# A two-layer Perceiver block on eight cores: order of the first weights and of the second scores, keys fetched by tile, more filler matmuls

## The diff under test

The first half of `ctx_r` is loaded ahead of the rest of `first` (wv, wo, bo), and the matmuls that use these weights stand behind the second quarter's weighing. The two one-column matmuls for the row constants move in front of the first scores. Five of six stores are waited for, then tile 0 of the first key group is fetched, the last store is issued, tile 0 of the second group fetched, and after the last store tile 1 of both. The second head's scores stand before the last group of `spread_queries`, and banks 6 and 7 change places. The number of fillers in seven places grows, in one it falls. On VectorE the addition to `xb` stands behind `copy_o0(1)` and the copy of `hid_t` ahead of the two instructions on `pair`.

```diff
-QUERY_BANKS = (3, 4, 5, 6, 7)
+QUERY_BANKS = (3, 4, 5, 7, 6)
-BUSY = {"loads": 9, "folded queries": 1, "first scores": 2, "second quarter": 1, "reading out": 1, "gates' rows": 3, "queries' rows": 3, "query parts": 4, "first exponentials": 3,
-        "soft mixture's rows": 5, "normalised heads": 2, "output's rows": 2, "self attention's rows": 4,
+BUSY = {"loads": 9, "folded queries": 1, "first scores": 1, "second quarter": 1, "one query part": 1, "later queries": 2, "queries turned": 1, "slots": 2, "reading out": 1, "gates' rows": 3, "queries' rows": 4, "query parts": 4, "first exponentials": 4,
+        "soft mixture's rows": 8, "normalised heads": 2, "output's rows": 2, "self attention's rows": 4,
@@ SyncE, the loads @@
+            sp.dma_start(ctx_r[:, 0:8, :], a["ctx_r"][:, 0:8, :]).then_inc(s["ctxr_in0"], 16)
             sp.dma_start(first[:, FIRST_NOW:], a["first"][:, FIRST_NOW:]).then_inc(s["firstb_in"], 16)
-            sp.dma_start(ctx_r[:, 0:8, :], a["ctx_r"][:, 0:8, :]).then_inc(s["ctxr_in0"], 16)
@@ SyncE, the keys @@
+            def bring(n, tile):
+                first_head, end = KEY_GROUPS[n]
+                heads, row = slice(first_head, end), TILE * tile
+                sp.dma_start(keys[row + DH:row + ROWS, heads, :],
+                             k_dram[tile, 0:2, :, heads].rearrange("p d h t -> (p d) h t").unsqueeze(1)
+                             .to_broadcast([REPEATED, PARTS, end - first_head, HALF])).then_inc(s[f"keys_in{n}"], 16)
+                sp.dma_start(keys[row:row + DH, heads, :], k_dram[tile, 2, :, heads]).then_inc(s[f"keys_in{n}"], 16)
+
+            sp.wait_ge(s["k_saved"], 16 * 5)
+            bring(0, 0)
             sp.wait_ge(s["k_low"], 4)
             save(1, 2)
+            bring(1, 0)
             sp.wait_ge(s["k_saved"], 16 * 2 * PARTS)
-            for n, (first_head, end) in enumerate(KEY_GROUPS):
-                heads = slice(first_head, end)
+            bring(0, 1)
+            bring(1, 1)
+            for n in range(2, len(KEY_GROUPS)):
                 for tile in range(2):
...
+                    bring(n, tile)
@@ ScalarE @@
+            act.wait_ge(s["pt0_psum"], 4)
+            act.activation(p0_t[:, 1536:2048], ps[:, 3, :], ACT.Copy).then_inc(s["pt0_late"], 1)
             act.wait_ge(s["fold_psum"], 3)
             act.activation(folds[:, 129:385], ps[:, 7, 129:385], ACT.Copy).then_inc(s["fold_ready"], 1)
-            act.wait_ge(s["pt0_psum"], 4)
-            act.activation(p0_t[:, 1536:2048], ps[:, 3, :], ACT.Copy).then_inc(s["pt0_late"], 1)
...
-            for n in range(4):
+            for n in range(3):
                 copy_queries(n)
             exponentials(0)
-            copy_queries(4)
+            copy_queries(3)
...
+                if i == 0:
+                    copy_queries(4)
@@ TensorE, the first cross attention @@
             keep_busy("first scores", 2)
+            pe.wait_ge(s["fold_ready"], 2)
+            mm(ps[:, 5, 0:1], xt, folds[:, 128:129], start=True, stop=True)
+            pe.wait_ge(s["fold_src"], 1)
+            mm(ps[:, 5, 1:2], ones[:, :], t2[:, 0:1], start=True, stop=True).then_inc(s["row_psum"], 1)
...
             transpose_first(2)
+            weigh_context(0)
+            transpose_first(3)
+            weigh_context(1)
             pe.wait_ge(s["firstb_in"], 16)
             pe.wait_ge(s["wob_ready"], 1)
             mm(ps[:, 7, 129:257], w["wv_t"], w["wo"], start=True, stop=True)
             mm(ps[:, 7, 257:385], ones[:, :], wob[:, :], start=True, stop=True).then_inc(s["fold_psum"], 1)
-            weigh_context(0)
-            transpose_first(3)
-            weigh_context(1)
             weigh_context(2)
@@ TensorE, the second cross attention @@
             transpose_rows(3)
+            keep_busy("queries turned", 4)
...
                         if i == 0:
+                            if r:
+                                keep_busy("one query part", 6)
                             pe.wait_ge(s["q_parts"], r + 1)
...
             spread_queries(0)
             spread_queries(1)
             scores(0)
-            for n in range(2, 5):
-                spread_queries(n)
+            spread_queries(2)
+            keep_busy("later queries", 6)
+            spread_queries(3)
+            keep_busy("later queries", 6)
             scores(1)
-            pe.wait_ge(s["queries_ready"], 4)
-            keep_busy("first exponentials", 6)
+            spread_queries(4)
+            pe.wait_ge(s["queries_ready"], 2)
+            keep_busy("first exponentials", 4)
@@ TensorE, the last layer @@
             transpose_rows(5)
+            keep_busy("slots", 3)
```

More of the change, by code:

```diff
@@ L663, in _ @@
             left_over(0)
-            dve.wait_ge(s["firstb_in"], 16)
-            link(dve.tensor_tensor(xb[:, :], x[0], w["bo_rows"], ALU.add))
             copy_p0(2)
@@ L674, in _ @@
             copy_o0(1)
+            dve.wait_ge(s["firstb_in"], 16)
+            link(dve.tensor_tensor(xb[:, :], x[0], w["bo_rows"], ALU.add))
             dve.wait_ge(s["fold_ready"], 3)
@@ L741, in _ @@
             low_part(3)
+            dve.wait_ge(s["ht_psum"], 2)
+            dve.tensor_copy(hid_t[:, 2:4, :].rearrange("p k n -> p (k n)"), ps[:, 7, 0:256]).then_inc(s["ht_ready"], 1)
             link(dve.tensor_reduce(pair, wts, AX_X, ALU.add))
@@ L744, in _ @@
             embedding_statistics(3)
-            dve.wait_ge(s["ht_psum"], 2)
-            dve.tensor_copy(hid_t[:, 2:4, :].rearrange("p k n -> p (k n)"), ps[:, 7, 0:256]).then_inc(s["ht_ready"], 1)
             dve.wait_ge(s["f0_psum"], 1)
@@ L1011, in _ @@
             transpose_first(0)
[L1012 to L1015, removed]
             keep_busy("second quarter", 6)
@@ L1125, in transpose_quarter @@
                 elif not before:
-                    pe.wait_ge(s["queries_ready"], {4: 2, 5: 3, 7: 5}[bank])
+                    pe.wait_ge(s["queries_ready"], {4: 2, 5: 3, 7: 4}[bank])
                 elif before[-1] in VIA_COPY:
@@ L1140, in weigh_values @@
                     pe.wait_ge(s["v_ready"], 2)
-                    pe.wait_ge(s["queries_ready"], 4)
+                    pe.wait_ge(s["queries_ready"], 5)
                 if half == 0 and g and VALUE_BANKS[g] == 6:
```

## The computation

```python
x = x + L0_xattn(layernorm(x), ctx, ctx, mask0, ...)     # one head, 128 queries, 2048 keys
x = x + L0_attn(layernorm(x), W_write, W_read, ...)      # decayed linear attention
x = x + L0_ffn(layernorm(x), ...)                        # 8 experts, top 2, gelu
x = x + L1_xattn(layernorm(x), ctx, ctx, group_prob, mask1, ...)
x = x + L1_attn(layernorm(x), W_qkv, b_qkv)              # causal self attention
x = x + L1_ffn(layernorm(x), ...)                        # soft mixture of 16 experts

def L1_xattn(query, key_in, value, group_prob, mask, ...):
    q, k, v = (split_heads(t @ w + b, 16) for t, w, b in ...)      # 16 heads of 8
    logits = einsum('bhqd,bhkd->bhqk', q, k) / sqrt(8) + (1 - mask) * -1e9
    attn = softmax(logits) * group_prob[:, None]
    out = einsum('bhqk,bhkd->bhqd', attn, v)
    return merge_heads(out) @ wo_k + wo_b
```

## Where the time went without the edit

| | |
|---|---|
| time, median of 3 runs | 154.63 us (154.52 to 155.92) |
| the profiled execution's own time | 154.15 us |
| its span, slowest core (core 2) | 152.3 us |
| spans of the 8 cores | 149.0 to 152.3 us |
| mean granted TensorE clock of the 8 cores | 0.956 to 0.977 |
| PE / DVE / ACT / POOL busy on core 2 | 89% / 74% / 60% / 36% |
| chain that ended last | PE 59%, DVE 16%, issue 9%, DMA 8% |

### Profiler output for the unedited kernel

How to read it: one execution, slowest core, us unless ns; L and a number is a source line. 1 busy time by engine, 2 the same in 40 slices (tenths; PEclk the granted TensorE clock), 3 DMA queues, 4 the chain that set the end, 5 groups by cost and what they waited for, 6 DMA issues and landing times.

```text
span 152.3 us, 2933 instructions; the slowest of 8 cores (149.0 to 152.3 us)
## 1 busy us (share of the span) xinstructions
PE 134.9 (89%) x1104; PEld 92.5 (61%) x1104; DVE 111.9 (74%) x251; ACT 91.5 (60%) x153; POOL 54.9 (36%) x66
## 2 busy tenths in 40 slices
PE   7899598778779987999999999995998759999994
PEld 7745394666547944566666666663756647455663
DVE  1358558997765879999999999996445357989751
ACT  3596454779127759798989898988223204945330
POOL 5500001100149264767766666666861010000000
PEclk9999999999975599999999999999999999999996
DMA  6799999862369999999300000007980000000000
GB/s 125 208 323 261 332 330 339 320 180 59 101 166 214 211 196 222 321 385 325 133 4 0 6 0 0 2 4 164 224 164 4 0 0 0 0 4 0 2 2 9
DMA packets 4863, 20.33 MB, mean 134 GB/s; under 512 B 832, under 2 KB 1344, under 8 KB 3872
## 3 DMA queue, kind: packets, MB, share of 16 engines
q1 hardware_dynamic: 4848, 20.13, 47.7%
HBM read 18.54 MB, written 1.59 MB: 132 GB/s over the span
## 4 chain that ended last, share of the span: by engine, by line
PE 59%; DVE 16%; issue 9%; DMA 8%; SPq 3%; ACT 2%; POOL 1%; POOLq 0%; DVEq 0%; ACTq 0%
PE ps L1133 18%; PE ps L1152 10%; DMA context<-in_ctx_r 8%; PE ps L1114 6%; PE ps L1248 4%; DVE lg L783 3%; PE ps L998 3%; PE ps L1095 2%; PE ps L1257 2%; PE ps L1268 2%; PE ps L1275 2%; SPq L251 2%; PE ps L1225 1%; PE ps L948 1%; PE ps L1161 1%
## 5 line engine op out<-in xcount | busy, mean ns | idle before, releaser
L360 POOL TENSOR_TENSOR weighted<-pc,g_t 128x512 f32<-128x512 f32 x30 | 37.9, 1282 | 21.4 <-ACT pc L474 21.4
L783 DVE CUSTOM_DVE_ANT_0 lg<-ps,mask 128x2048 f32<-128x2048 f32 x16 | 36.6, 2289 | 5.1 <-PE ps L1114 4.6
L465 ACT ACTIVATE lg<-lg,cols 128x2048 f32<-128x2048 f32 x16 | 32.0, 2003 | 8.6 <-DVE cols L783 8.5
L1133 PE MATMUL ps<-start,lg 128*128 128x128 f32 x256 | 35.8, 286 | 1.2 <-ACT lg L465 0.9
L1133 PEld LDWEIGHTS ps<-start,lg 128*128 128x128 f32 x256 | 28.7, 145 | 13.4 <-issue 7.9
L793 DVE TENSOR_TENSOR weighted<-ps,g_t 128x512 f32<-128x512 f32 x34 | 21.8, 683 | 2.2 <-PE ps L1133 2.2
L474 ACT ACTIVATE pc<-ps 128x512 f32<-128x512 f32 x30 | 16.2, 583 | 1.2 <-PE ps L1133 1.2
L948 PE MATMUL ps<-ones 128*128 128x128 f32 x92 | 15.9, 318 | 1.0 <-POOL ones L322 1.0
L1152 PE MATMUL ps<-weighted,v 128*32 128x256 f32 x256 | 16.7, 384 | 0.0
L320 POOL TENSOR_TENSOR rstd<-ve,minus_half 128x1 f32<-128x1 f32 x6 | 3.3, 553 | 33.1 <-DVE ve L571 33.1
L948 PEld LDWEIGHTS ps<-ones 128*128 128x128 f32 x92 | 14.1, 229 | 1.8 <-POOL ones L322 1.0
(11 more groups left out here) (234 smaller groups left out, 213.0 us busy)
## 6 DMA issues: line engine op xcount, KB each, us to landing
keys_space<-k_dram SPq DMA_DIRECT2D x6, 384.0 KB
early<-in_wu SPq DMA_DIRECT2D x1, 2048.0 KB, 17.9
context<-in_wg SPq DMA_DIRECT2D x1, 2048.0 KB, 23.5
keys_space<-in_bgu SPq DMA_DIRECT2D x2, 1024.0 KB, 10.9
k_dram<-saved SPq DMA_DIRECT2D x6, 256.0 KB, 4.6
context<-in_ctx_t SPq DMA_DIRECT2D x2, 512.0 KB, 6.3
early<-in_mask SPq DMA_DIRECT2D x4, 256.0 KB, 7.6
context<-in_ctx_r SPq DMA_DIRECT2D x2, 512.0 KB, 12.6
```

Source lines behind the costliest of these rows:

```text
L360: pool.tensor_tensor(weights[i // 2 % 2][:, 4 * q:4 * q + 4, i % 2, :], pc[:, n % COPIES, :].rearrange("p (c n) -> p c n", c=4), g_t[:, 4 ...
L465: act.activation(ring[i % 3], ring[i % 3], ACT.Exp, bias=mn[:, i % 3:i % 3 + 1], scale=-1.0, accum_out=den1[:, i:i + 1]).then_inc(s["exp_r ...
L783: dve.tensor_tensor_reduce(ring[i % 3], ps[:, 0:4, :].rearrange("p a n -> p (a n)"), mask1[:, :], 1.0, FAR, ALU.add, ALU.min, mn[:, i % 3: ...
L1133: ins = tp(ps[:, bank, n * 128:(n + 1) * 128], ring[i % 3][:, c * 128:(c + 1) * 128], ident)
```

## Expected

The prediction saw the change act on the wait for the context's rows and the start of the 16 heads: 0.2 + 0.3 + 0.7 + 0.8, about 2.0 us, plus some 0.2 us from last-layer fillers, gave 152.4 us (150.6 to 154.6).

## Timing with the edit

The kernel now needs 2.6% more time.

The changed kernel takes 157.92 us (157.17 to 158.43 us), against 154.57 us for the kernel before beside it. The ratio is 1.026 with a 95% interval of 1.018 to 1.034: slower by 2.6%.

The account below looks back on a forecast made before the run.

Parts of the forecast that it names:

- The longer filler runs cost little, as they stand in waits.: Fillers at the start of the 16 heads: the longer runs were claimed to cost little; no size was given.
- The second scores gain 0.7 us.: Second head's scores, which waited behind 3 us of query spreading: moved ahead of its last group, they gain 0.7 us.
- If the clock holds: First scores and first twelve transposes at full clock: some 1.5 us gained, chance about one half, so 0.8 us counted.
- I count 0.3 us: First keys' fetches: two going earlier bring the keys about 1.1 us sooner, counted as 0.3 us because of the queries.
- the case for slower: Start of the heads: held sixth store, clock falling anyway, fillers at half clock delaying scores about 1 us; 155.7 us.
- The first weights behind the context's rows, 0 to 0.3 us.: Wait before weighing: rows some 0.6 us sooner, folding matmuls then cost about 0.6 us; 0 to 0.3 us, summed as 0.2.
- The way to the other side, 155.7 us.: Strongest way to slower: sixth store held, clock falls, added fillers at half clock push scores back about 1 us.

## Review

### Why the prediction was wrong

I forecast 152.4 us, faster; it took 157.92 us. The main cause of the outcome is the five filler matmuls added between the first head's scores and the first transposes of the second cross attention. They were put there to hold the clock. On seven of eight cores the clock fell all the same: on two just ahead of the first scores, on five 0.3 to 2.3 us behind them. TensorE had no idle time in that stretch, and at half clock each filler delayed the second scores or the transposes by 0.5 us or more. Put alone into the kernel before, these five fillers lengthened the stretch from the first to the fourth head's scores from 11.50 to 15.77 us (median of 8 cores); on cores that were at half clock equally long, 10.2 us, it took 11.7 to 12.6 us without them (four cores) and 14.8 us with them (one core; the other seven, longer at half clock, 15.4 to 16.2), and 14.5 to 14.8 us in the whole changed kernel. Taken out of the changed kernel they shortened it from 14.77 to 13.13 us on the median core. On one chip, the changed kernel without them took 154.8 to 156.0 us, and with them and the keys fetched as before 156.2 to 158.4 us.

**"The longer filler runs cost little, as they stand in waits."** This is the step that failed. It held for the fillers in the last layer: the last 95.6 us are unchanged. It held nearly for those ahead of the query matmuls: on the slowest cores the last matmul before the first scores ends 3.93 us behind the start of the transpose of the normalised rows, where before it was 3.62, and the wait for the keys hides the 0.3 us. It did not hold behind the first scores. There TensorE's timeline of the kernel before has no wait to fill: query matmuls (L1095), the second scores (L1114, start 48.01), three fillers (L948) and the first transposes (start 50.41) stand back to back at half clock:

```profile
44.95 3.12 PE L1095 MATMUL ps<-q_split,spread 32*128 32x128 bf16 x36
...
48.98 1.65 PE L948 MATMUL ps<-ones 128*128 128x128 f32 x6
```

Counted from each start to the next, the fillers there take 4.2 us on the slowest core of the changed kernel (1.15 + 1.15 + 1.87) instead of 1.43, which is 2.7 us of the 3.8 us by which the first scores to the first transposes grew. The other 1.1 us are the query matmuls themselves: 36 in one run took 3.06 us, and in three groups of 12 they took 1.39 us each. One of the two cuts is made by fillers and one by the second scores, so about 3.3 us are the fillers' and 0.5 us the new order's.

**"The second scores gain 0.7 us."** It failed with that step. They came 6.04 us after the first on the slowest core, where before it was 4.03. The term was too large besides. With the fillers taken out they came 3.63 us after the first on the two cores that were at half clock by then, as VectorE's mask of the first head frees the banks no sooner, which is 0.4 us better than 4.03; on the other six they came after 3.20 us, as on three cores of before. And the last twelve query matmuls (1.4 us at half clock) then stand between the second scores and the first transposes, which I didn't count. With the fillers out, putting the second scores behind these matmuls again shortened the stretch to the fourth scores from 12.1 to 12.4 us to 11.3 to 11.7 us on cores with equally long half clock: the new order cost more than it gained.

**"If the clock holds", chance one half, 1.5 us.** It held on one of eight cores. That core had the shortest span of both kernels (147.7 us) and took 10.54 us for the stretch in which the slowest core took 16.24. I took the fillers as a help for the clock. Those between the query parts did not keep it; they may have made it fall later, though no run has them alone: on one chip it fell ahead of the first scores on 14 of 16 cores in two variants of the kernel before, and on 2 of 16 in two variants of the changed one. Those behind the first scores did not keep it either. What did was filling the wait for the keys: with eight more fillers put into it, and the five others left in place, all eight cores of the profiled execution kept full clock and the stretch took 10.54 us; the time was 0.993 of before (0.989 to 0.996). So the fillers' cost is nearly all a cost at half clock: with full clock the first transposes came 5.66 us behind the first scores, against 5.24 us on the two cores of before that were at full clock there. Half clock is 1.2 GHz for 2.4 GHz. The Trainium skill ("TensorE: Matmul & The Clock Gate", What's actually happening) says that "the default state is throttled, and activity releases the throttle", and under Loop structure matters more than you think it names a long wait for a DMA between matmuls as the way to lose the clock. This case's traces agree in part: on the slowest core 1.72 us of waiting, then 0.50, and on all cores 1.00 with the wait filled. But on one core of the kernel before the clock fell at 41.06 us and the wait for the keys began only at 41.7, after shorter gaps; and they agree less on the release, as told below.

**"I count 0.3 us" for the earlier fetches.** The sign was wrong. I had named the wait for five stores as a danger and priced it only in the case for slower. The sixth store started 1.22 us after its data was ready (0.03 before) and took 3.18 us to land (2.84 before), 1.5 us in all, which is more than the 1.1 us that two earlier fetches save. The transpose of the normalised rows ahead of the second cross attention, 0.4 us sooner, gained nothing, as the keys' arrival hangs on the store and not on it. From this row transpose to the first scores it became 0.87 us more on the median core. The new order of keys put alone into the kernel before cost 0.8 us there (5.09 against 4.30 us with the old order on the same chip), and its time stayed within the noise (1.004, 0.993 to 1.014), so it is the lesser cause.

**The first weights behind the context's rows, 0 to 0.3 us.** The mechanism was right, but the wait of 1.48 us that it starts from was one core's: on the slowest core of after it is gone, and weighing (the weights times the context's rows) starts at 16.33 us. On five of the eight cores of before it had started at 16.6 to 17.0 with no such wait, and with the folding matmuls now behind it, the row transpose came 0.46 us sooner on the median core (38.10 to 37.64). About 0.36 us of that lie behind VectorE's last part of the keys, which ends 3.38 instead of 3.74 us ahead of that transpose in every execution with the changed order of VectorE; no run undid that order alone. That leaves about 0.1 us for the weights.

**The way to the other side, 155.7 us.** This was the case for slower in the prediction. It named both mechanisms that came true, the held store and fillers at half clock, but priced them together at about 1 us. Between the row transpose and the fourth head's scores the slowest core of the changed kernel took 5.2 us more than the slowest of before (1.50 + 3.70), and the median core 4.1 us more (0.87 + 3.27).

### What to carry to other kernels

A filler is free only where its engine would wait at the clock that it will really have. Look first where the clock falls, and put fillers into the waits ahead of that place; behind the fall they are plain work, at about double price (two took 1.22 us at half clock and 0.71 at full), and they can lie on a path that is hidden at full clock. A transfer is not made earlier by issuing it earlier if the issuing queue then waits in front of another one on which the same consumer depends: give the early part its own place only where nothing ready stands behind it. And cut the profile at the same few instructions on every core: here one lucky core showed what the kernel does at full clock, and cores that were at half clock equally long could be compared across executions.

### What the runs showed of the hardware

- A TensorE that is shown busy all the time can stay at half clock for long: on the slowest core of the changed kernel, busy 2.00 of every 2.00 us from 44 to 56 us at a granted clock of 0.50. With the fillers alone in the kernel before, the half clock lasted 13.6 us on most cores, where in the kernel before without them it lasted 3.4 to 10.2 us. More filler work behind the fall did not shorten it.
- The length of the wait alone doesn't tell whether the clock falls: in the changed kernel's profiled execution the clock fell on a core with 0.31 us of waiting for keys, 2.3 us after its first scores, and never on one with 0.59 us.
- bf16 matmuls of 32 rows pay for being cut up, by fp32 fillers or by bf16 matmuls of 56 rows: by the durations of their rows, 36 in one run took 3.12 us at half clock and each group of twelve 1.46; at full clock 36 took 1.77 us and twelve 0.84.
- The sixth store of the keys, 256 KB, landed in 2.84 us (median of 8 cores) with no fetch around it, and in 3.18 to 3.87 us with two fetches issued just ahead of it and two behind.
- In the last layer some cores show a granted clock of 0.81, neither full nor half: four of the eight cores in the run with the wait for keys filled, 2.9 us longer there than the cores at 1.00. The Trainium skill (the same page, Seeing it yourself) states 13/16, which is 0.81, for a die with three or more cores in dense matmuls; the number agrees, but here two cores of each die show it and the other two don't, in the same stretch of the execution.
